# Two expert units in token halves and scan inputs one tile ahead, in a fused state-space and expert kernel

**Profiler page.** The page is one execution under the profiler, slowest core; times in us unless marked ns, Lnnn a source line. Parts: engine busy times, 40 slices in busy tenths (PEclk is TensorE's granted clock), DMA queues, the critical chain, the costliest instruction groups (busy, mean ns, idle before and its releaser), DMA issues.

```text
span 1597.6 us, 21029 instructions; the slowest of 8 cores (1593.9 to 1597.6 us)
## 1 busy us (share of the span) xinstructions
PE 1520.5 (95%) x7045; PEld 692.8 (43%) x7100; DVE 818.1 (51%) x1156; ACT 403.8 (25%) x647; POOL 113.3 (7%) x200
## 2 busy tenths in 40 slices
PE   4685998999999999999999999999999999999996
PEld 2233444544444444444444444444444444444442
DVE  5877786555355435544544215553454355435556
ACT  1557737321022002201220001220121022102245
POOL 3130130000000000000000000000000000000000
PEclk9687999999999999999999999999999999999998
DMA  8956587544344444443444686453444444544464
GB/s 151 197 131 185 106 159 162 120 88 89 73 89 93 80 79 79 89 90 72 94 80 80 120 151 125 80 101 72 79 93 80 80 80 89 96 75 83 80 244 178
DMA packets 27078, 171.41 MB, mean 107 GB/s; under 512 B 4768, under 2 KB 4896, under 8 KB 7648
## 3 DMA queue, kind: packets, MB, share of 16 engines
q0 software_dynamic: 20512, 135.01, 46.6%
q1 hardware_dynamic: 6464, 35.05, 6.0%
HBM read 288.28 MB, written 16.78 MB: 191 GB/s over the span
## 4 chain that ended last, share of the span: by engine, by line
PE 87%; DVE 5%; issue 3%; ACT 2%; DMA 1%; DVEq 0%; POOL 0%; ACTq 0%; SPq 0%; POOLq 0%
PE big L701 46%; PE big L676 26%; PE big L630 8%; PE big L694 3%; DVE s_xs L1412 2%; DVE big L1399 1%; DMA s_xtB<-xtok 1%; PE big L574 1%; PE big L471 1%; DMA s_o<-ones 1%; PE big L480 1%; PE big L491 0%; ACT s_junk L1017 0%; ACT s_dA L1000 0%; PE big L607 0%
## 5 line engine op out<-in xcount | busy, mean ns | idle before, releaser
L676 PE MATMUL big<-s_wdbuf,s_h 128*128 128x512 bf16 x1999 | 440.6, 379 | 2.7 <-issue 0.2
L676 PEld LDWEIGHTS big<-s_wdbuf,s_h 128*128 128x128 bf16 x2048 | 200.3, 98 | 242.4 <-issue 1.8
L701 PE MATMUL big<-s_xsum,s_gubuf 128*128 128x512 f16 x976 | 230.6, 379 | 0.0
L701 PE MATMUL big<-s_z4T,s_wsum 128*128 128x512 f16 x976 | 230.6, 379 | 0.0
L1519 DVE TENSOR_TENSOR s_facc<-big,s_facc 128x1024 f32<-128x1024 f32 x96 | 117.6, 1225 | 207.1 <-PE big L676 207.1
L701 PE MATMUL big<-s_z4T,s_gubuf 128*128 128x512 f16 x976 | 221.9, 379 | 0.0
L630 PE MATMUL big<-s_z4T,s_gubuf 128*128 128x512 f16 x704 | 160.4, 383 | 2.3 <-ACT s_z4T L1041 2.3
L1272 ACT ACTIVATE s_u<-big 128x512 f32<-128x512 f32 x61 | 36.3, 595 | 459.2 <-PE big L701 459.2
L701 PEld LDWEIGHTS big<-s_z4T,s_wsum 128*128 128x128 bf16 x976 | 95.5, 98 | 115.1
L701 PEld LDWEIGHTS big<-s_xsum,s_gubuf 128*128 128x128 bf16 x976 | 95.5, 98 | 115.2
L701 PEld LDWEIGHTS big<-s_z4T,s_gubuf 128*128 128x128 bf16 x976 | 95.5, 98 | 115.2
(11 more groups left out here) (218 smaller groups left out, 1220.3 us busy)
## 6 DMA issues: line engine op xcount, KB each, us to landing
s_gubuf<-Wgu POOLq DMA_DIRECT2D x80, 1024.0 KB, 8.2
s_wdbuf<-Wdn POOLq DMA_DIRECT2D x40, 1024.0 KB, 8.2
s_xcb<-xTc POOLq DMA_DIRECT2D x16, 512.0 KB, 22.7
s_x2e<-x_stash SPq DMA_DIRECT2D x8, 1024.0 KB, 14.2
out<-s_x2e SPq DMA_DIRECT2D x7, 1024.0 KB, 4.0
x_stash<-s_mrA SPq DMA_DIRECT2D x6, 1024.0 KB, 7.5
s_xtA<-xtok SPq DMA_DIRECT2D x4, 1024.0 KB, 10.2
s_xtB<-xtok SPq DMA_DIRECT2D x4, 1024.0 KB, 7.3
```

What stands on the lines that cost most here:

```text
L676: m = e.matmul(slot[q_of(n)][:, 512 * b:512 * b + 512], h_sb[g][:, o:o + 128], wdbuf[wd_at(G)][:, 512 * k:512 * k + 512], start=(k == 0), ...
L701: m = e.matmul(bank(s, i)[:, :], w[:, 128 * kk:128 * kk + 128], x[:, 512 * kk:512 * kk + 512], start=(start and kk == 0), stop=(kk == 7), ...
```

**Old kernel.**

| | before |
|---|---|
| median of 3 runs | 1600.26 us (1598.81 to 1600.70) |
| profiled execution, its own time | 1599.1 us |
| span of the profiled core (8 cores: 1593.9 to 1597.6) | 1597.6 us |
| TensorE matmul busy | 1520.5 us, 95% |
| VectorE busy | 818.1 us, 51% |
| ScalarE busy | 403.8 us, 25% |
| GpSimd busy | 113.3 us, 7% |
| mean granted TensorE clock, share of full speed | 0.978 |
| chain that ended last | TensorE 87%, VectorE 5%, issue 3%, ScalarE 2% |

**Computes.**

```python
# selective state-space block (96 channels, 16 states), then residual and layer norm
x = layer_norm(feat_patch) @ in_proj_W.T             # (4, 2048, 2048) -> 96 channels
x = silu(depthwise_conv3(x) + conv_b)
dbc = x @ x_proj_W.T                                 # 6 + 16 + 16
delta = softplus(dbc[..., :6] @ dt_proj_W.T + dt_proj_b) * 0.001
state_t = exp(delta * A) * state_(t-1) + delta * B * x      # for each of 96 x 16 states
y = (state_t . C) + x * D
out = y @ out_proj_W.T + feat_patch                  # then x + layernorm(out)
# expert layer on the normalised result, 2048 -> 8192 shared and 2048 -> 1024 routed
shared = (silu(x @ sh_gate.T) * (x @ sh_up.T)) @ sh_down.T
routed = (silu(x @ r_gate.T) * (x @ r_up.T)) @ r_down.T * comb_w   # comb_w from a top-2 router
# then x + layernorm(shared + routed)
```

**Modification.**

- Expert units 0 and 1 are computed in two halves of 256 tokens. The first halves are issued between the last turns (one half unit's gate matmuls after turn 1, its up matmuls after turn 2, and the second unit's first half after turn 3), the second halves around the projections of chunk 2. VectorE copies each first half from PSUM to SBUF; the sigmoid and the products of these two units work on two pieces of 256.
- All 24 tiles of chunks 2 and 3 are issued one after every eight matmuls of units 2 to 7. GpSimd instead of VectorE keeps the last column of tiles 0 to 7 of chunk 2.
- In chunks 0 and 1 the product with B runs one tile ahead of the scan; in chunk 0 it is written to SBUF (three buffers), in chunk 1 three PSUM banks hold it instead of two. In every chunk the matmul for that product is issued ahead of the one for the decay.

```diff
+    hc_t = [at(f"s_hc{i}", (128, 512), F32, Q0 + (56 + 2 * i) * K) for i in range(2)]
...
+    dBu_b = [putj(f"s_dBu{i}", (128, 512), F32) for i in range(2)] + [at("s_dBuz", (128, 512), F32, Q0 + 168 * K)]
...
+
+    def step_bank(n):
+        return pb[(5, 6, 3)[n % 3]] if 12 <= n < 24 else pb[5 + n % 2]
+
+    def step_in(n):
+        return dBu_b[n % 3][:] if n < 12 else step_bank(n)[:, :]
...
             n = 12 * c + j
             if j == 0:
                 if c < 3:
-                    e.wait_ge(v_dus, c + 1)
-                else:
-                    e.wait_ge(g_dus, 1)
-                if c == 2:
-                    e.wait_ge(v_V, 4)
-                    e.wait_ge(a_r1, 2)
-            if n:
-                e.wait_ge(a_dA, n)
-            e.matmul(pb[4][:, :], selDbf[:, 128 * j:128 * (j + 1)], dus_bf[c % 2][:],
-                     start=True, stop=True).then_inc(p_da, 1)
-            if j == 0:
-                if c < 3:
                     e.wait_ge(v_du, c + 1)
                 else:
                     e.wait_ge(g_du, 1)
                 if c == 2:
+                    e.wait_ge(v_V, 4)
+                    e.wait_ge(a_r1, 2)
                     e.wait_ge(v_mr, 8)
-            if n > 1:
+            if n == 14:
+                e.wait_ge(a_C, 1)
+            elif 14 < n < 26:
+                e.wait_ge(v_xs, n - 2)
+            elif n >= 26:
                 e.wait_ge(v_xs, n - 1)
-            e.matmul(pb[5 + n % 2][:, :], selDbf[:, 128 * j:128 * (j + 1)], du_bf[c % 2][:],
+            elif n > 1:
+                e.wait_ge(v_dbu, n - 1)
+            if n == 25:
+                e.wait_ge(v_hc, 1)
+            e.matmul(step_bank(n)[:, :], selDbf[:, 128 * j:128 * (j + 1)], du_bf[c % 2][:],
                      start=True, stop=True).then_inc(p_db, 1)
+            if j == 0:
+                if c < 3:
+                    e.wait_ge(v_dus, c + 1)
+                else:
+                    e.wait_ge(g_dus, 1)
+            if n:
+                e.wait_ge(a_dA, n)
+            if n == 24:
+                e.wait_ge(v_hc, 2)
+            e.matmul(pb[4][:, :], selDbf[:, 128 * j:128 * (j + 1)], dus_bf[c % 2][:],
+                     start=True, stop=True).then_inc(p_da, 1)
...
+        def half_mm(k, half, up):
+            dst = (pb[6] if k == 0 else pb[4]) if half == 0 else pb[2 * k]
+            for kk in range(KC):
+                o = 512 * kk + 256 * half
+                m = e.matmul(dst[:, 256 * up:256 * up + 256],
+                             gubuf[k][:, 2048 * up + 128 * kk:2048 * up + 128 * kk + 128],
+                             z4T[0][:, o:o + 256], start=(kk == 0), stop=(kk == KC - 1))
+            if half == 0 and up:
+                m.then_inc(p_hc, 1)
+            elif half:
+                m.then_inc(p_un if up else p_g, 1)
+
         turn(0)
         out_half(3, 1)
         turn(1)
+        e.wait_ge(d_gu[0], 16)
+        e.wait_ge(a_zT, 2)
+        e.wait_ge(v_mr, 8)
+        half_mm(0, 0, 0)
         turn(2)
         r1(1)
+        half_mm(0, 0, 1)
         turn(3)
+        e.wait_ge(d_gu[1], 16)
+        e.wait_ge(a_dA, 24)
+        half_mm(1, 0, 0)
+        half_mm(1, 0, 1)
+        gu_open(0, 0, 0)
+        half_mm(0, 1, 0)
+        xproj(2)
+        half_mm(0, 1, 1)
+        dtproj(2)
+        half_mm(1, 1, 0)
+        sel_b(2)
+        half_mm(1, 1, 1)
 
         def between(k, i):
-            if k == 0 and i == 3:
-                xproj(2)
-            elif k == 0 and i == 6:
-                dtproj(2)
-            elif k == 1 and i == 0:
-                sel_b(2)
-            elif k == 1 and (i == 5 or i == 7):
-                scan_in(2, (i - 5) // 2)
-            elif 2 <= k <= 4 and (i == 2 or i == 5 or i == 7):
-                scan_in(2, 3 * k - 4 + (0 if i == 2 else i // 2 - 1 if i == 5 else 2))
+            if i % 2:
+                t = 4 * (k - 2) + i // 2
+                scan_in(2 + t // 12, t % 12)
+                if t >= 15:
+                    y_sum(3, t - 15)
             elif k == 3 and i == 0:
                 xproj(3)
-            elif k == 3 and i == 3:
+            elif k == 3 and i == 4:
                 dtproj(3)
             elif k == 3 and i == 6:
                 sel_b(3)
-            elif k == 4 and i == 4:
+            elif k == 4 and i == 0:
                 sel_c(3)
-            elif k == 5 and i == 0:
-                scan_in(2, 11)
-            elif k == 5 and i >= 3 and i % 2:
-                scan_y((i - 3) // 2)
-            elif k == 6 and i % 2:
-                scan_y(3 + i // 2)
-            elif k == 7 and (i % 2 == 0 or i == 7):
-                scan_y(7 + (i + 1) // 2)
-
-        def scan_y(j):
-            scan_in(3, j)
-            if j >= 3:
-                y_sum(3, j - 3)
-
-        for k in range(8):
+
+        for k in range(2, 8):
             gu_open(0, k, 0)
             for i in range(8):
                 gu_mm(0, k, 0, i // 4, 4 * (i % 4), 4 * (i % 4) + 4)
...
             if G >= 2:
                 e.wait_ge(v_ev, GU_UNITS[G - 2] + 1)
-            e.activation(ex_buf(G)[:], slot[q_of(n)][:, 0:512], AF.Relu, bias=GUARD).then_inc(a_fe, 1)
+            if G < 2:
+                e.wait_ge(p_un, G + 1)
+                e.wait_ge(v_hc, G + 1)
+                e.activation(ex_buf(G)[:, 0:256], hc_t[G][:, 0:256], AF.Relu, bias=GUARD)
+                e.activation(ex_buf(G)[:, 256:512], pb[2 * G][:, 0:256], AF.Relu, bias=GUARD).then_inc(a_fe, 1)
+            else:
+                e.activation(ex_buf(G)[:], slot[q_of(n)][:, 0:512], AF.Relu, bias=GUARD).then_inc(a_fe, 1)
             e.wait_ge(a_fe, 2 * G + 1)
             e.activation(ex_buf(G)[:], ex_buf(G)[:], AF.Exp, scale=-1.0, bias=GUARD).then_inc(a_fe, 1)
...
         soft1(2)
         soft2(2)
         b_rows(2)
-        sig_a(3)
-        sig_b(3)
         silu_a(1, 1)
-        decay(2, 0)
-        silu_b(1)
-        decay(2, 1)
-        silu_c(1)
-        ubf(3)
-        decay(2, 2)
-        silu_a(2, 2)
-        decay(2, 3)
-        silu_b(2)
-        decay(2, 4)
-        silu_c(2)
-        dbc(3)
-        decay(2, 5)
-        soft1(3)
-        decay(2, 6)
-        silu_a(3, 3)
-        decay(2, 7)
-        silu_b(3)
-        silu_c(3)
-        soft2(3)
-        b_rows(3)
-        decay(2, 8)
-        silu_a(4, 4)
-        c_rows(3)
-        decay(2, 9)
-        silu_b(4)
-        decay(2, 10)
-        silu_c(4)
-        decay(2, 11)
-        for k in range(5, 8):
-            t = 3 * (k - 5) + (k == 7)
-            decay(3, t)
-            if k > 5:
-                decay(3, t + 1)
-                t += 1
-            silu_a(k, k)
-            decay(3, t + 1)
-            silu_b(k)
-            decay(3, t + 2)
-            silu_c(k)
-        decay(3, 11)
+        for t in range(24):
+            decay(2 + t // 12, t % 12)
+            if t == 0:
+                silu_b(1)
+                silu_c(1)
+                sig_a(3)
+                sig_b(3)
+            elif t == 2:
+                ubf(3)
+            elif t == 4:
+                dbc(3)
+            elif t == 5:
+                soft1(3)
+            elif t == 6:
+                soft2(3)
+            elif t == 7:
+                b_rows(3)
+            elif t == 8:
+                c_rows(3)
+            k = (t + 6) // 4
+            if t % 4 == 2:
+                silu_a(k, k)
+            elif t % 4 == 3:
+                silu_b(k)
+            elif t and t % 4 == 0:
+                silu_c(k)
+        silu_c(7)
...
-        def scan(c, j):
+        def dbu(c, j):
             n = 12 * c + j
             e.wait_ge(p_db, n + 1)
             if j == 0:
                 e.wait_ge(a_Bp, c + 1)
-            dBu = pb[5 + n % 2][:, :]
-            e.tensor_mul(dBu, dBu, Bp_b[c % 2][:]).then_inc(v_dbu, 1)
+            if 3 <= n < 12:
+                e.wait_ge(v_xs, n - 2)
+            e.tensor_mul(step_in(n), step_bank(n)[:, :], Bp_b[c % 2][:]).then_inc(v_dbu, 1)
+
+        def scan(c, j):
+            n = 12 * c + j
+            if c >= 2 or j == 0:
+                dbu(c, j)
+            if c < 2 and j < NJ - 1:
+                dbu(c, j + 1)
             e.wait_ge(a_dA, n + 1)
             e.wait_ge(v_dbu, n + 1)
-            if c == 3:
-                e.wait_ge(v_st, n - 35)
+            if c == 3 and j >= 8:
+                e.wait_ge(v_st, j - 7)
             elif c:
                 e.wait_ge(g_st, n - 11)
-            if 2 <= n < 26:
+            if 2 <= n < 34:
                 e.wait_ge(g_st, n - 1)
             if c == 2 and j == 0:
                 e.wait_ge(g_pr, 12)
             elif c % 2 and j >= 2:
                 e.wait_ge(g_pr, 12 * (c // 2) + j - 1)
-            e.tensor_tensor_scan(xs_b[n % 2][:], dA_b[n % 2][:], dBu,
+            e.tensor_tensor_scan(xs_b[n % 2][:], dA_b[n % 2][:], step_in(n),
                                  state_cols[:, j:j + 1] if c else 0.0, ALU.mult, ALU.add).then_inc(v_xs, 1)
-            if c == 2:
+            if c == 2 and j >= 8:
```

(50 more changed lines are left out.)

**Outcome.** Slower: a run takes 0.78% more time than it did.

The changed kernel took 1613.45 us (median) against 1600.48 us for the kernel before on the same chip: ratio 1.0078, 95% interval [1.0065, 1.0092]. It is slower, by 13.0 us as the medians stand and by 12.5 us as the ratio has it (0.0078 of 1600). The medians in this document count every execution, also the few in which the cores of one or both dies ran at a lower granted clock and took longer (one of the four here took 1750.26 us, at 0.89 to 0.90 on cores 0 to 3); the ratios leave these out, and where the two differ the ratio is the one to go by.

A forecast was written before the change was run, and what follows sets the result against it. Three limits were to take turns: TensorE idle awaiting normalised tiles, TensorE at a low clock, then TensorE full. About 1 us left from the halves plus 2 us upstream made 3 us faster: 1597.2 us, range 1592.3 to 1600.8.

The forecast's parts named there:

- gains little: Chunk 1, product one tile ahead: paced by TensorE's own matmuls, so little gain; no size given.
- a gain of 2 us: Chunk 0, product one tile ahead: paced by VectorE, so it gains about 2 us.
- VectorE's 4.8 us of scans waiting for the product before them: Chunks 0 and 1: 4.8 us of VectorE's waits are scans on the product just before them.
- some 3.5 us more expert work: Ahead of chunk 2's first scan input, which stays near 169.5 us: about 3.5 us more expert work done.
- The two waits of TensorE foreseen for chunk 2's chain: After the last turn: TensorE, with less left to do, waits twice for chunk 2's state-space chain, some 3 us in all.
- The last two turns: Turning of token tiles: first halves run at the low clock and push the last two turns back 1 to 2 us.
- The stage of chunks 2 and 3: Scans of chunks 2 and 3: VectorE paces the first fourteen tiles at 2.4 us; 2 to 3 us of lead lost.
- The way to a slower time that was named: VectorE's second half-unit copy delays chunk 2's chain at low clock; stage grows 4 us, to about 1604 us; slower 0.10.

**Why the prediction was wrong: a ring of waits through four engines.**

The forecast was 1597.2 us, 3 us faster; the changed kernel took 12.5 us longer than the kernel before, by the ratio.

**The main cause: the look-ahead closed a ring in chunk 1.** This is the step that failed first and cost most. The prediction held that chunk 1 is paced by TensorE's own matmuls, so that a product one tile ahead "gains little" there, and put no cost on it. It did not ask what the look-ahead makes each scan wait for. The measured cost is 5.7 us in chunk 1: its state sums took 29.8 us from the first to the last instead of 24.1. The chain of waits of the changed kernel (core 6, start, us, what; the shortest pieces are left out) shows one turn of the ring:

```profile
90.01 1.28 DVE s_xs L1438
...
91.55 1.16 POOL s_pr L1918
92.71 0.14 issue
92.85 1.07 PE big L591 x2
93.92 0.86 PE big L488 x4
94.78 0.23 PE big L569
95.11 0.06 DVE big L1418
95.44 0.27 issue
95.71 1.28 DVE s_xs L1438
97.16 0.08 issue
97.26 1.16 POOL s_pr L1918
...
98.56 1.07 PE big L591 x2
```

Read it as a circle: GpSimd multiplies the scan of tile n-2 by C (1.16 us); TensorE sums it (L591), does four matmuls of chunk 2's input work that stand next in its list (L488, sums over the input's features), and only then the selection matmul of tile n+1 (L569); VectorE makes product n+1, and because that product stands ahead of scan n in VectorE's list, scan n (L1438) starts only now; then GpSimd takes scan n. From one state sum to the next but one it is 98.56 - 92.85 = 5.71 us for two tiles, 2.85 us a tile. In the kernel before scan n needed only its own selection matmuls, ahead of that state sum; the same circle then spans three tiles, 5.7 / 3 = 1.9 us (an estimate from this chain), less than the 2.17 us of TensorE's own work, so it was not what set the pace there. Two edits, one on either side of the circle, show it: with the state sum one tile further behind the kernel took 1604.71 us instead of 1613.45, and chunk 1's state sums 22.3 us instead of 29.8; with chunk 1's product put back beside its scan, and all else left changed, it took 1603.24 us. That is 7 to 8 of the 12.5 us (by the ratios to the kernel before, 1.0078 less 1.0033 or 1.0028). With the look-ahead and the new order of the selection matmuls alone put into chunks 0 and 1 of the kernel before, it took 1607.67 us, ratio 1.0056.

The Trainium skill (TensorE: Matmul & The Clock Gate, Part 3, The mechanism) states that matmuls are strict FIFO. The trace agrees: the PSUM bank that the selection matmul of tile n+1 writes is free when the scan of tile n-2 ends, at 91.29 us (the first line above), and its inputs are there from the start of the chunk. Yet TensorE stands idle for 1.18 us ahead of the state sum at 92.85 us, and this ready matmul starts behind it and the four others, at 94.62 us.

The Trainium skill (Perfetto Trace Analysis, Optimization Strategy) says that the same gap repeating on the engine that should be saturated can mean too few buffers. Here such a gap, 1.2 us before every second state sum, had another cause: one place in an instruction list took it away, with the buffers as they were.

**Chunk 0: forecast a gain of 2 us, measured a loss.** The prediction counted VectorE's 4.8 us of scans waiting for the product before them as time to be had. It put chunk 0's gain at 2 us. In the trace of the kernel before (core 0, 49 to 85 us) these waits of chunk 0 come to 2.0 us in 11 times, and in the changed kernel they are gone. But from chunk 0's first scan input to chunk 1's first state sum it takes 36.7 us instead of 34.0; with chunk 1's product put back, 35.2. So 1.2 us are lost in chunk 0 and 1.5 at the head of chunk 1. In place of the old waits the products of chunk 0, asked for one tile sooner, wait for their selection matmuls: 3.6 us in 4 times (core 6), the longest 1.77 us:

```profile
68.48 0.69 DVE L1418 TENSOR_TENSOR s_dBu<-big,s_Bp 128x512 f32<-128x512 f32 x1 [1.77 <-PE big L569]
```

Its selection matmul stands on TensorE behind the decay matmul of the tile before, which had waited 4.30 us until ScalarE had made a decay between two steps of chunk 1's sigmoid, and behind eight small matmuls of 1.86 us. The reading is from the trace; no run took this one step alone.

**The halves: right in kind.** The forecast was that the first scan input of chunk 2 stays where it was and that some 3.5 us more expert work is done by then. With the halves and the weaving alone, and chunks 0 and 1 as in the kernel before, chunk 1's last state sum to that input took 62.7 us against 62.2, with the work of 72 instead of 56 unit matmuls of 512 columns done. Without the halves and with the same weaving it took 65.2 us. The two waits of TensorE foreseen for chunk 2's chain are there with the halves and the weaving alone (core 0), 1.45 us for its activation and 2.10 us for softplus, 3.5 us where 3 were named. The last two turns came 1.4 and 1.2 us later after turn 1 than in the kernel before (core 6 against its core 0), within the 1 to 2 us named.

**The stage of chunks 2 and 3: the term was mis-sized.** Of the 3.5 us of expert work done ahead, the forecast let 2 to 3 us be lost again in the stage from the first to the last scan input of chunks 2 and 3. The stage had sixteen matmuls less to do (3.5 us) and still took 65.5 us instead of 62.9, so 6.1 us were lost. VectorE did set the pace where the forecast put it: with the halves and the weaving alone its scans come every 2.12 us, with 1.45 us more for a unit's products at every fourth, up to about the fourteenth tile. Left out was ScalarE: between the first and second decay of chunk 2 the change puts six activations, and the second scan waits for its decay (changed kernel, core 6):

```profile
178.82 0.62 ACT L1100 ACTIVATE s_ex<-s_ex 128x512 f32<-128x512 f32 x1
179.53 0.63 ACT L1104 ACTIVATE s_ex<-s_ex 128x512 f32<-128x512 f32 x1
180.06 0.71 ACT L958 ACTIVATE s_e<-s_u,s_tiny 96x512 f32<-96x512 f32 x1
180.86 0.63 ACT L960 ACTIVATE s_e<-s_e 96x512 f32<-96x512 f32 x1
181.58 0.63 ACT L964 ACTIVATE s_e<-s_e 96x512 f32<-96x512 f32 x1
182.30 0.63 ACT L966 ACTIVATE s_e<-s_e 96x512 f32<-96x512 f32 x1
182.84 0.67 ACT L1028 ACTIVATE s_dA<-big,s_A 128x512 f32<-128x512 f32 x1
...
183.81 1.28 DVE L1438 TENSOR_TENSOR_SCAN s_xs<-s_dA,s_state,big 128x512 f32<-128x512 f32 x1 [2.65 <-ACT s_dA L1028]
```

Spreading these six activations over three tiles took that wait away and gave a wait of 3.12 us at TensorE's projection of chunk 3 instead; the time stayed (ratio 1.0036 against 1.0038). What is needed is both early, and no run shows an order that gives it; that ScalarE's wait made the stage longer is so far read from the trace, not shown by a run. With the halves and the weaving alone the kernel took 1605.60 us, ratio 1.0038: this part of the change is the second, smaller part of the loss. Which of its steps costs this is open.

**The way to a slower time that was named** (the copy of the second half unit holds up chunk 2's activation at a low clock) did not happen: on the changed kernel's core 6 that copy ended 0.4 us before the last step of the activation's sigmoid did, and VectorE's finish of the activation waited for the sigmoid.

**Open.** In the profiled executions the slowest core stands 8 us above the median core in the changed kernel, 1 us in the kernel before. Part of it is seen: that core started chunk 0 about 2.5 us later than the median one, and TensorE waits 4.3 us there at the second token group's projection, for a VectorE step whose token tile comes late by DMA; on the other cores it waits 0.5 us or not at all. The same wait is 3.2 us on the slowest core with the state sum moved back, 2.3 and 2.7 us on the two slowest with the halves and the weaving alone, 3.3 us with the weaving without halves, and 0.8 us at most in the kernel before and 1.2 us with the look-ahead alone. It is no part of the stage times above, and it is a likely reason why the second loss is 6 us by the ratio where the stages up to chunk 3's last scan input show 3 on the median core; no run shows it. Why the load is late was not tried.

**What to carry to other kernels.**

Before moving an instruction ahead in one engine's list, follow what it waits for through the lists of all engines back to itself, and divide the length of that circle by the number of tiles it spans: a look-ahead on one engine can take a tile out of the circle, and 5.7 us over two tiles is slower than 5.7 us over three. Where one engine looks one tile further ahead, let the consumer that closes the circle run one tile further behind: here that took back 7.2 of the 12.5 us. A wait of an engine that is not the pace of its stage (here VectorE's 0.17 us between product and scan) is no gain to be had.

**What the hardware showed beyond that.**

The halves also kept the granted clock up. With the halves and the weaving alone TensorE was busy 14.55 of the 22 us from 128 to 150 us (core 0), and the granted clock of the next 18 us was 0.91, and 0.91 to 1.00 over the eight cores. In the kernel before it had been busy 10.43 of the 22 us, and the next 18 us were at 0.75, and 0.75 to 0.82 over the cores; with the same weaving but without the halves these 18 us were at 0.62 to 0.82. Between the turns of the changed kernel the first sixteen half-width matmuls still took 3.57 us, at the lower of the two levels, and the next sixteen 1.92 us (core 6). The 48 behind the last turn took 5.40 us, at full clock; in the kernel before sixteen full-width ones, a third fewer columns, had taken 6.16 us.

The same wait does not cost every core the same. With the six activations spread, TensorE waited 3.12 us at the projection of chunk 3 on all eight cores; on four of them the granted clock fell behind it, and the stage of chunks 2 and 3 took 67.3 us instead of 65.6.
